# Reordered engine streams, held-back weight transfers, zero matmuls and a product on GpSimd in a six-layer decoder

### What is the reference?

```python
x = x + window_attention(layernorm(x))     # A: 16 heads of 8, windows of 128 tokens, step 64
x = x + cross_attention(layernorm(x), ctx) # B: 8 heads of 16, keys from ctx_768 (256 x 96)
x = x + experts(layernorm(x))              # C: 16 experts, top 2, hidden 64, plus a shared MLP
#   h = u * silu(g);  z = sum over experts of cw * h @ W2
x = x + retention(layernorm(x))            # D: 16 heads, decay mask, group norm over tokens, @ Wout
x = x + cross_attention(layernorm(x), ctx) # E: 16 heads of 8, scores clipped
x = x + experts(layernorm(x))              # F: 8 experts, top 2, hidden 64
```

### What was edited?

- Transfers: `a_wo` and `a_woT` (128 KB) leave the pack wA for a pack of their own, wO. SyncE issues wO once in0 has landed, wB once wA has, wC once wO has.
- TensorE's order: the products of weights for D and E move from ahead of layer B's scores to behind its second tile's output, residual sums go behind scores, and E's keys and values stand between the parts of D's output. D's scores and E's queries are split in two steps each, with a signal for each.
- Zero matmuls: `busy.BANK.N` is N matmuls of 512 columns on a zero tile, 25 of them added at nine places in A, D, E and F; after the second scores of B and of E, five more add zeros to a bank of the scores before the scores are signalled.
- GpSimd multiplies `ga` by `uc` for k = 0 and 2; VectorE keeps k = 1 and 3.

```diff
+AFTER = {"wO": "in0", "wB": "wA", "wC": "wO"}
 PE_ORDER = """
-    busy.7.8 A.xc A.spr A.q A.k A.v A.cw B.kv A.s.0 A.s.1 A.s.2 A.tok.0 A.t.0 A.t.1 A.t.2 A.pv.0 A.pv.1 A.tok.1
-    A.yt.0 A.y.0 A.yt.1 A.y.1 W.c0 W.c1 B.spr.0 B.pri.0 B.q.0 B.spr.1 W.b B.s1.0 B.pri.1 B.q.1 B.s1.1 B.sh.0 B.s2.0 B.sh.1 B.s2.1
+    busy.7.8 A.xc busy.7.2 A.spr A.q A.k A.v A.s.0 A.s.1 A.s.2 A.cw B.k A.tok.0 A.t.0 A.t.1 B.v A.t.2 A.pv.0 A.tok.1 A.pv.1
+    A.y.0 A.yt.0 A.y.1 A.yt.1 W.c0 B.spr.0 B.spr.1 B.q.0 B.q.1 W.b0 B.s1.0 B.pri.0 B.pri.1 B.s1.1 B.sh.0 B.s2.0 B.sh.1 B.s2.1
...
-    C.th.2 C.z.2 C.th.3 D.u C.z.3 D.s1.0 D.tqk.1 D.kv.1 D.s1.1 D.o.0 D.o.1 D.av E.kv D.prev D.y
-    E.spr E.pri E.q E.s1.0 E.s1.1 E.sh.0 E.s2.0 E.sh.1 E.s2.1 E.pv.0 E.pv.1 E.pv.2 E.pv.3 E.y
-    F.lg F.gu.0 F.gu.1 F.res F.ht.0 F.z.0 F.ht.1 F.z.1
+    C.th.2 D.u C.z.2 D.s1.0 C.th.3 C.z.3 D.s1.1 D.tqk.1 busy.3.2 D.s1.2 D.kv.1 D.s1.3 D.o.0 E.kv D.o.2 D.o.3 busy.3.3 D.av D.prev busy.3.3 D.y
+    busy.3.4 E.spr busy.3.1 E.q.0 E.q.1 E.pri E.s1.0 E.s1.1 E.sh.0 E.s2.0 E.sh.1 E.s2.1 E.pv.0 E.pv.1 E.pv.2 E.pv.3 E.yp E.y
+    F.lg F.gu.0 F.gu.1 F.res busy.7.8 F.ht.0 busy.7.1 F.z.0 F.ht.1 busy.7.1 F.z.1
...
 POOL_ORDER = """
-    set.0 set.1 A.root set.2 B.root.0 B.root.1 set.3 C.root.0 C.root.1 M.bc D.root.0 D.root.1 D.xh M.own D.groot E.root M.e
+    set.0 set.1 A.root set.2 B.root.0 B.root.1 set.3 C.root.0 C.root.1 C.h.0 M.bc C.h.2 D.root.0 D.root.1 D.xh M.own D.groot E.root M.e
...
+                if pack in AFTER:
+                    sp.wait_ge(sem(f"{AFTER[pack]}_in"), 16)
                 sp.dma_start(pack_sb[pack][:, :], packs[pack]).then_inc(sem(f"{pack}_in"), 16)
...
+            def c_hidden(k):
+                pool.wait_ge(sem("C.ga"), k + 1)
+                pool.wait_ge(sem("C.uc"), k + 1)
+                tt(hC[:, k, :], ga[:, k, :], uc[:, k, :], ALU.mult).then_inc(sem("C.hG"), 1)
...
+            def add_zeros(bank, n):
+
+                for _ in range(n):
+                    last = mm(ps[:, bank, :], idle_in[:, 0:P], idle_in[:, :], start=False, stop=True, skip_group_check=True)
+                return last
...
             def c_turn(k):
-                pe.wait_ge(sem("C.h"), due("C.h", k + 1))
+                pe.wait_ge(sem(("C.hG", "C.h")[k % 2]), k // 2 + 1)
```

More of the change, by code:

```diff
@@ L38 @@
     "in1": [("xT", 256), ("cent", 128)],
-    "wA": [("a_wq", 128), ("a_wk", 128), ("a_wv", 128), ("a_wo", 128), ("a_woT", 128),
+    "wA": [("a_wq", 128), ("a_wk", 128), ("a_wv", 128),
            ("a_bq", 1), ("a_bk", 1), ("a_bv", 1), ("bo", 3), ("bv", 2), ("share", NW), ("half", SHARERS)],
+    "wO": [("a_wo", 128), ("a_woT", 128)],
     "ctx": [("ctxT", 256), ("b_wk", 256), ("b_wv", 128), ("e_wk", 256), ("e_wv", 128)],
@@ L71 @@
     A.stats A.aggr A.xn A.qz A.mx.0 A.mx.1 A.mx.2 A.share.0 A.share.1 A.share.2
[L72 to L78, removed]
+    B.stats.0 B.aggr.0 B.x.0 B.stats.1 B.aggr.1 B.xn.0 B.x.1 B.xn.1 B.qz.0 B.qz.1 B.mx.0 B.q2.0 B.mx.1 B.q2.1
+    B.rden.0 B.on.0 B.rden.1 C.x.0 C.stats.0 C.aggr.0 B.on.1 C.mx.0 C.mi.0 C.nml.0 C.pick.0 C.hs.0 C.cw.0 C.ga.0 C.x.1 C.stats.1 C.aggr.1
+    C.uc.0 C.ga.1 C.uc.1 C.h.1 C.mx.1 C.mi.1 C.nml.1 C.pick.1 C.hs.1 C.cw.1
+    C.ga.2 C.uc.2 D.stats.0 D.aggr.0 D.qd.0 D.km.0 C.ga.3 C.uc.3 C.h.3 D.kd D.cm.0 D.ub D.mask.0 D.mask.1
+    D.qd.1 D.km.1 D.stats.1 D.aggr.1 D.cm.1 D.qq D.mask.2 D.gs.0 D.mask.3 D.gs.1 D.ga D.st2 D.osel D.gv
+    D.norm E.stats E.aggr E.xn E.qz.0 E.qz.1 E.mx.0 E.cl.0 E.q2.0 E.mx.1 E.cl.1 E.q2.1
+    E.pc.0 E.pc.1 E.pc.2 E.pc.3 E.on F.stats F.aggr F.x F.mx F.mi F.nml F.pick F.cw F.sg.0 F.su.0 F.sg.1 F.su.1
     F.h.0 F.h.1
@@ L151, in bass_decoder_kernel @@
         pri = {s: sb(f"pri{s}", [P, NT, P]) for s in "BE"}
-        wcA = sb("wcA", [P, P + 1])
-        wc0 = sb("wc0", [P, 384])
-        wc1 = sb("wc1", [P, 384])
+        wcA = sb("wcA", [P, P])
+        wcB = sb("wcB", [P, P])
+        wcD = sb("wcD", [P, 384])
+        wcO = sb("wcO", [P, 2, P])
         bcol = sb("bcol", [P, 2])
@@ L158, in bass_decoder_kernel @@
         kT = sb("kT", [P, SEQ])
-        vA = sb("vA", [P, NW, DM])
+        vA = sb("vA", [P, NW * P + 1])
         pA = sb("pA", [P, NW, P])
@@ L214, in bass_decoder_kernel @@
         ps = ctx.enter_context(nc.psum_tensor("ps", [P, 8, 512], F32))
+        D_BANK = (4, 0, 2, 6)
         def rows(g):
@@ L317, in gate_times_up @@
                 tt(tu[:, k], sg[:, k], su[:, k], ALU.mult).then_inc(sem("F.tu"), 1)
-            todo = {"set": setup, "A.root": lambda: root_both("A"), "B.root": lambda t: root("B", t), "C.root": c_root,
+            todo = {"set": setup, "A.root": lambda: root_both("A"), "B.root": lambda t: root("B", t), "C.root": c_root, "C.h": c_hidden,
                     "M.bc": means_bc, "D.root": d_root, "D.xh": own_stream, "M.own": means_own,
@@ L361, in a_v @@
                     last = mm(ps[:, 4, w * P:(w + 1) * P], v[:, a:a + P], W["a_wv"], start=True, stop=True)
+                last = mm(ps[:, 4, NW * P:NW * P + 1], cent, W["bo"][:, 0:1], start=True, stop=True)
                 last.then_inc(sem("A.v"), 1)
             def a_centred():
-                mm(ps[:, 1, 0:P], W["a_woT"], cent, start=True, stop=True)
-                mm(ps[:, 1, P:P + 1], cent, W["bo"][:, 0:1], start=True, stop=True).then_inc(sem("A.cwm"), 1)
+                pe.wait_ge(sem("wO_in"), 16)
+                mm(ps[:, 1, 0:P], W["a_woT"], cent, start=True, stop=True).then_inc(sem("A.cwm"), 1)
             def b_keys():
@@ L373, in b_keys, with b_keys_values @@
                 last.then_inc(sem("B.k"), 1)
+            def b_keys_values():
                 pe.wait_ge(sem("A.cw"), due("A.cw", 1))
@@ L413, in a_yt @@
                 pe.wait_ge(sem("A.oT"), due("A.oT", t + 1))
-                mm(ps[:, (5, 7)[t], 0:P], wcA[:, 0:P], oA[:, t], start=True, stop=True).then_inc(sem("A.yt"), 1)
+                mm(ps[:, (5, 7)[t], 0:P], wcA[:, :], oA[:, t], start=True, stop=True).then_inc(sem("A.yt"), 1)
             def w_c0():
-                pe.wait_ge(sem("wD_in"), 16)
[L418 to L422, removed]
-                    last = mm(ps[:, 3, n * P:(n + 1) * P], W[w], cent, start=True, stop=True)
-                last.then_inc(sem("W.c1m"), 1)
@@ L426, in w_bias @@
[L426 to L432, removed]
+                pe.wait_ge(sem("wB_in"), 16)
@@ new lines, in w_c0, with w_b0, w_bias @@
+                pe.wait_ge(sem("A.oT"), due("A.oT", 1))
+                mm(ps[:, 3, 0:P], W["b_woT"], cent, start=True, stop=True).then_inc(sem("W.c0m"), 1)
+            def w_b0():
+                pe.wait_ge(sem("W.c0"), 1)
+                w_bias(0, wcB[:, :], P)
+            def w_bias(n, w, at):
+                mm(ps[:, 3, at:at + 1], cent, W["bo"][:, n + 1:n + 2], start=True, stop=False, skip_group_check=True)
+                mm(ps[:, 3, at:at + 1], w, W["bv"][:, n:n + 1], start=False, stop=True, skip_group_check=True).then_inc(sem(f"W.b{n}m"), 1)
@@ new lines, in w_c1, with w_c2 @@
+            def w_c1():
+                pe.wait_ge(sem("wD_in"), 16)
+                pe.wait_ge(sem("B.rden"), due("B.rden", 2))
+                mm(ps[:, 2, 0:384], cent, W["d_wqkv"], start=True, stop=True).then_inc(sem("W.c1m"), 1)
+            def w_c2():
+                pe.wait_ge(sem("B.on"), due("B.on", 2))
+                for n, w in enumerate(("d_woT", "e_woT")):
+                    last = mm(ps[:, 3, n * P:(n + 1) * P], W[w], cent, start=True, stop=True)
+                last.then_inc(sem("W.c2m"), 1)
@@ L434, in bias_rows, with w_b1 @@
+            def w_b1():
+                pe.wait_ge(sem("W.c2"), 1)
+                w_bias(1, wcO[:, 1, :], 2 * P)
             def bias_rows(bank, s, n, at):
@@ L456, in b_scores @@
                     pe.wait_ge(sem("B.vs"), due("B.vs", 1))
-                    pe.wait_ge(sem("W.c0"), due("W.c0", 1))
-                    pe.wait_ge(sem("W.b"), due("W.b", 1))
+                    pe.wait_ge(sem("W.b"), 1)
                 else:
@@ L463, in b_scores @@
                         last = mm(ps[:, 4 * t + g, r * SEQ:(r + 1) * SEQ], qB[rows(g), t, r, :], kB[rows(g), r, :],
-                                  start=True, stop=True)
+                                  start=(r == 0), stop=(t == 0 and r == 1), skip_group_check=True)
+                if t == 1:
+                    last = add_zeros(7, 5)
                 last.then_inc(sem("B.s1"), 1)
@@ L505, in b_yt, with b_y_prior @@
                 pe.wait_ge(sem("B.on"), due("B.on", t + 1))
-                last = mm(ps[:, (0, 6)[t], 0:P], wc1[:, 0:P], oB[:, t], start=True, stop=True)
+                last = mm(ps[:, (0, 6)[t], 0:P], wcB[:, :], oB[:, t], start=True, stop=True)
                 last.then_inc(sem("B.yt"), 1)
+            def b_y_prior(t):
+                if t == 0:
+                    pe.wait_ge(sem("B.rden"), due("B.rden", 1))
+                else:
+                    pe.wait_ge(sem("B.p"), due("B.p", 4))
+                mm(ps[:, (1, 7)[t], 0:P], ident, pri["B"][:, t], start=True, stop=False)
             def b_y(t):
```

(129 more changed lines are left out.)

34 lines of the change are left out of this document (17 added, 17 removed).

### What does the profiler show before the change?

One profiled execution on the slowest core, in us unless ns is written; L12 is line 12 of the kernel. 1 busy time (PEld: TensorE's weight loads), 2 busy tenths in 40 slices (PEclk: granted clock), 3 DMA queues, 4 the chain that ended last, 5 costly groups with the idle time before them and its releaser, 6 DMA issues.

```text
span 117.0 us, 2160 instructions; the slowest of 8 cores (112.1 to 117.0 us)
## 1 busy us (share of the span) xinstructions
PE 87.6 (75%) x875; PEld 68.3 (58%) x875; DVE 54.6 (47%) x154; ACT 29.4 (25%) x68; POOL 14.6 (12%) x44
## 2 busy tenths in 40 slices
PE   5929979884879998739977856569779549957181
PEld 2418958763758885335656736359665438946060
DVE  1211244308730475994675068671216762368600
ACT  5001375120064104045413201007100064101311
POOL 4400003600000030300020044010200000002400
PEclk9995999999555799999999999965555955799955
DMA  3999997000000000000000000000000000000000
GB/s 99 182 264 349 294 274 282 20 0 0 0 0 6 0 8 0 0 0 0 0 0 3 6 0 0 0 6 0 0 0 0 0 0 6 0 0 8 0 0 22
DMA packets 1562, 5.35 MB, mean 46 GB/s; under 512 B 176, under 2 KB 688, under 8 KB 1424
## 3 DMA queue, kind: packets, MB, share of 16 engines
q1 hardware_dynamic: 1552, 5.21, 15.0%
HBM read 5.15 MB, written 0.07 MB: 45 GB/s over the span
## 4 chain that ended last, share of the span: by engine, by line
PE 57%; DVE 25%; DMA 6%; issue 4%; ACT 4%; POOL 2%; SPq 1%; DVEq 0%; ACTq 0%; POOLq 0%
PE ps L485 8%; DMA wA_sb<-wA_dram 6%; DVE nmE L1151 4%; DVE nmB L986 4%; PE ps L573 4%; DVE scm L1096 3%; PE ps L538 2%; PE ps L544 2%; PE ps L749 2%; PE ps L622 2%; PE ps L470 2%; PE ps L686 2%; PE ps L478 2%; PE ps L699 2%; PE ps L643 2%
## 5 line engine op out<-in xcount | busy, mean ns | idle before, releaser
L893 ACT ACTIVATE pB<-ps 128x1024 f32<-128x1024 f32 x4 | 3.9, 1022 | 10.6 <-PE ps L699 10.6
L830 ACT ACTIVATE pB<-ps 128x1024 f32<-128x1024 f32 x4 | 3.9, 1021 | 8.6 <-PE ps L478 8.6
L1151 DVE TENSOR_REDUCE nmE<-ps 128x8 f32<-128x2048 f32 x2 | 4.6, 2288 | 2.3 <-PE ps L686 2.3
L573 PEld LDWEIGHTS ps<-hT,wC_sb 128*128 128x128 f32 x32 | 3.9, 191 | 3.0 <-ACT hT L853 3.0
L573 PE MATMUL ps<-hT,wC_sb 128*128 128x128 f32 x32 | 4.6, 286 | 1.3 <-ACT hT L853 1.3
L1096 DVE TENSOR_TENSOR scm<-ps,cm 128x1024 f32<-128x1024 f32 x4 | 4.9, 1216 | 0.4 <-PE ps L622 0.4
L478 PE MATMUL ps<-q2B,kB 32*128 32x128 f32 x64 | 4.2, 436 | 1.0 <-DVE q2B L991 1.0
L986 DVE TENSOR_REDUCE nmB<-ps 128x8 f32<-128x2048 f32 x2 | 4.6, 2283 | 0.0
L478 PEld LDWEIGHTS ps<-q2B,kB 32*128 32x128 f32 x64 | 3.6, 323 | 1.6 <-DVE q2B L991 1.6
L538 PE MATMUL ps<-wC_sb,xC 128*128 128x512 f32 x8 | 4.2, 602 | 0.5 <-DVE statsC L936 0.5
L333 PE MATMUL ps<-idle_in 128*128 128x512 bf16 x8 | 3.6, 631 | 1.2 <-DVE idle_in L1197 1.2
(11 more groups left out here) (305 smaller groups left out, 210.6 us busy)
## 6 DMA issues: line engine op xcount, KB each, us to landing
wC_sb<-wC_dram SPq DMA_DIRECT2D x1, 1744.0 KB, 14.2
wF_sb<-wF_dram SPq DMA_DIRECT2D x1, 772.0 KB, 16.3
wD_sb<-wD_dram SPq DMA_DIRECT2D x1, 641.0 KB, 15.5
in_sb<-in_dram SPq DMA_DIRECT2D x2, 192.0 KB, 3.1
ctx_sb<-ctx_dram SPq DMA_DIRECT2D x1, 384.0 KB, 7.9
wA_sb<-wA_dram SPq DMA_DIRECT2D x1, 326.5 KB, 6.8
wD_sb<-wD_dram SPq DMA_DIRECT2D x1, 320.0 KB, 9.4
wB_sb<-wB_dram SPq DMA_DIRECT2D x1, 263.0 KB, 7.9
```

Of the source, the lines that this page charges most:

```text
L573: last = mm(ps[:, (0, 3)[k // 2], 256:384], W["c_w2"][:, w * P:(w + 1) * P], hT[:, k, b * P:(b + 1) * P], start=False, stop=(k % 2 == 1 an ...
L830: A(tiled(pB[:, t, r, :], SEQ), ps[:, 4 * t:4 * t + 4, r * SEQ:(r + 1) * SEQ], ACT.Exp, scale=SCALE_B).then_inc(sem("B.p"), 1)
L893: A(tiled(pE[:, r, ab, :], SEQ), ps[:, 4 * r:4 * r + 4, ab * SEQ:(ab + 1) * SEQ], ACT.Exp, scale=SCALE_E).then_inc(sem("E.p"), 1)
L1151: V.tensor_reduce(maxima(r), ps[:, 4 * r:4 * r + 4, :].rearrange("p g (a k) -> p g a k", a=2), AX.X, ALU.max, negate=True).then_inc(sem("E ...
```

### What were the times without the change?

| what | before |
|---|---|
| device time, median of 3 | 118.62 us (118.51 to 118.97) |
| profiled execution's own time | 119.09 us |
| its span on the slowest core | 117.0 us (cores 112.1 to 117.0) |
| busy in the span | PE 87.6, PEld 68.3, DVE 54.6, ACT 29.4, POOL 14.6 us |
| chain that ended last | PE 57%, DVE 25%, DMA 6%, issue 4%, ACT 4%, POOL 2% |

### What did the forecast say?

TensorE was taken to bound the kernel, by its work in the chain and a granted clock near half. Terms summed to 15.2 us, giving 103.4; with 2 taken off the gain, the forecast was 105.5 us, range 101.5 to 110.5.

### What happened to the run time?

New time over old: 0.960, so faster.

The changed kernel takes 113.94 us (median of 4 executions, 113.63 to 114.25) against 118.8 us before: a ratio of 0.960, 95% interval 0.952 to 0.969. It is faster, as forecast, but by 4.9 us where 13 were forecast.

The account below looks back on a forecast made before the run.

Parts of the forecast that it names:

- Moving E's keys into D's waits gives about 4 us: From 77.2 us: E's keys and values moved into D's waits, with E's residual behind E's scores, give about 4 us.
- Layers C and D together gain 0.5: Layers C and D: with the reordering, and GpSimd's slower product counted, a gain of 0.5 us together.
- If the zeros hold the clock, B gains 2.5 and E 3: Low-clock stretches shrink by a third to a half if zeros hold the clock: 3 us in E, 2.5 B, 1.5 F.
- The start: Up to B's scores: shorter wait for wA, about 1.5 us; weight products and residual sums moved behind the scores, about 2.2.
- the turn comes about 0.7 us later: GpSimd's product takes some 1.4 us against 0.69 on VectorE, so the turn behind it comes about 0.7 later.

### Why was the prediction wrong?

The main cause: seven of nine stretches of the program gain, together 13.1 us (medians of eight cores), and half of that is given back in layer D, where the stretch from first to last statistics grew from 18.4 to 23.0 us, and in layer B, where the one from the first maxima to the reciprocal grew from 9.2 to 11.3. The largest part is one move, E's keys and values between the two parts of D's output: with them back behind D's average, in the place of three of the zeros, the kernel took 110.83 us instead of 113.94.

- **"Moving E's keys into D's waits gives about 4 us": this step failed.** The forecast took D to have a wait of that size. There the keys and values cost something even at full clock: 1.5 us of them run in part beside VectorE's last mask, and from that mask to D's last statistics it took 3.0 us with them and 2.4 without. On seven of the eight cores the clock was near half at that place. On the slowest the same work took 2.9 us, D's second output started only when it was done, and the stretch took 5.8 us; with the keys moved back it took 2.4 to 2.9 on all cores. Behind the average, where the keys were taken from, 2.8 us pass anyway between D's last statistics and its normalised output, and there they cost nothing once the clock is up. The stretch behind D did gain 1.9 us (5.6 to 3.7), but the new place was not needed for it: with the keys behind the average and the zeros kept it is 3.7 as well.
- **"Layers C and D together gain 0.5": wrong by 3.4 us.** C gained 1.7. D lost 4.6, the keys' place included. With D's old order back, and the keys left between the outputs, a core's mean span fell from 108.7 to 105.9 us; 1.7 us of that is the order itself, at full clock, and the rest is fewer cores losing the clock in D: in the profiled executions five of eight kept it with the old order, and five of 32 in four kernels with the new order and the zeros in D. At full clock D took 16.9 us before and 19.9 after; of these 3.0 us the order is 1.7, the keys' place 0.6, and 0.7 stay unexplained. On TensorE D's state product and first scores now stand ahead of C's last products, for which the second tile waits, and on VectorE two masks stand ahead of the second tile's keys: its statistics come 11.8 us after the first tile's, and came 8.8 after them before.
- **"If the zeros hold the clock, B gains 2.5 and E 3": half right.** The zeros do work. Without any of them the kernel took 116.79 us, so they are worth 2.9 us of the 4.9, at a mean clock of 0.941 over the cores against 0.856. But they work where TensorE is otherwise idle: E's head took 4.8 us from statistics to first maxima, 7.2 without any zeros and 7.0 before, and F 13.2, 14.5 and 14.3 (forecast a gain of 1.5). From E's statistics to its reciprocal the gain was 2.7 us, near the 3 that were forecast, but it came in the head and not in the sums and values. B lost 2.1 us where 2.5 were to be gained. Five zeros stood behind its second scores, ahead of the shift that waits for the first maxima. On the slowest core TensorE reached them at 22.57 us, when these maxima were already done (21.85), so they delayed the shift by 1.19 us; without them, and without E's five, the kernel took 112.53 us, and B's stretch was 1.5 us shorter. In E's exponents, sums and values the clock was still 0.66, and the 112 matmuls of the sums and values took 4.94 us where they had taken 4.68.
- **The start was mis-sized, in the other direction.** Forecast were 1.5 us for the transfers and 2.2 for products and sums moved behind B's scores, 3.7 in all; measured are 3.4 to B's norm and 2.3 from there to the first maxima. The transfers alone, on the kernel before, gave 2.1 us. B's sums were moved behind its first scores only: both and their copy stand ahead of the second scores, and without the five zeros B's stretch from the first maxima on was still 0.6 us longer than before.
- **GpSimd: "the turn comes about 0.7 us later" did not come true.** The product took 1.27 us (forecast 1.4) against 0.69 on VectorE, but TensorE asks for it later in either case: the first ended at 42.6 us, and TensorE began to turn it at 44.7. With both products on VectorE again, cores at a clock of 0.968 had the same span, 105.7 us, and those at 0.908 one 0.3 us shorter. The Trainium skill, "GPSIMD Engine Reference", section 3.1 Elementwise, gives a ratio of 1.96 for an addition of two float32 tensors of 2048 elements. The trace agrees roughly for this product of 512: 1268 ns against 690, a ratio of 1.84.
- **That the slowest core sets the time was not weighed.** The forecast read one core. Over 32 core spans of the changed kernel, cores at a mean clock of 0.968 needed 105.7 us on average, and those at 0.904 to 0.909 needed 111.1 to 112.0; each of the four executions had at least one of these. The device time was 2.2 to 2.3 us above the slowest span, so eight cores of the first kind would by estimate have come out near 108 us, inside the range that was given (101.5 to 110.5). So a fall of the clock that only some cores have costs this kernel nearly as much as one that all have: with D's old order the cores fell to 105.9 us on average, the kernel only to 112.95.

The Trainium skill, "TensorE: Matmul & The Clock Gate", section "HAM oscillation — how this bites in real kernels", describes a kernel in which TensorE waits for a transfer in each round and starts the next one at the low clock. The trace agrees only in part. The clock fell here as well, at 66.5 us on the slowest core, and its mean was 0.58 from 64.8 to 76.0 us. But TensorE had been busy for 3.14 us of the 5.00 from 51 us and 2.95 of the 4.00 from 61 us, its longest wait there was 1.1 us and for VectorE, and one core kept the full clock with the same waits.

### What carries over to other kernels?

Fill an engine's wait with useful work only if the work also fits at the clock that the engine may have there; the best fill in this kernel was work that is needed later, in a wait that another engine imposes whatever happens: E's keys behind D's average. Filler in front of a signal is not free because the receiver is busy: ask when TensorE reaches it, and whether the next instruction behind it is already due. On eight cores, read the stretches of all cores and not of one, and value a change by its slowest core.

### What did the runs show of the hardware?

- Eight cores that run one program lose the clock at different places, and their spans spread by it: 108.1 to 116.8 us in one kernel (before), where the mean granted clock ran from 0.926 to 0.827. The Trainium skill, "TensorE: Matmul & The Clock Gate", section "What's actually happening", calls the start of the full clock "run-variable". Here the falls inside the program vary as well, and by core.
- In one execution of the kernel with D's old order, the same scores, products and E's keys took 6.4 us on core 3 and 10.7 on core 2. A fall of the clock there costs 4.3 us.
- What makes one core keep its clock in D and another lose it is left open. In the changed kernel seven cores lost it, between 64 and 67 us, and core 2 kept it after the same instructions in the same order; it had reached B's norm 2.3 to 3.9 us later than the others.
